# Inverse softmax sums spread by DMAs instead of TensorE, and value mixing paired, in a graph-attention stage

### Which function is being tuned?

```python
def gat_layer(x, graph, W, b):
    h = x @ W
    s = jnp.einsum('bnd,bmd->bnm', h, h) * graph
    s = jnp.where(s == 0.0, NEG_INF, s)
    a = jax.nn.softmax(s, axis=2)
    return jnp.einsum('bnm,bmd->bnd', a, h) + b
...
heads = jax.vmap(lambda W, b: gat_layer(flow_x, graph, W, b))(Wh, bh)
H, B, N, D = heads.shape
cat = jnp.moveaxis(heads, 0, 2).reshape(B, N, H * D)
x = jax.nn.leaky_relu(cat, negative_slope=0.01)
out = gat_layer(x, graph, W_out, b_out)
```

### What was edited?

The spreading products on TensorE, their diagonals on GpSimd, and ScalarE's copy of `o_ps` go. The SyncE queue instead stores four columns of inverse sums (128x4, transposed, so 512 single elements) to a line in HBM, waits, and loads that line back to all 128 partitions; each half has its own line, rows and semaphores. VectorE scales `o_ps` from PSUM by these rows, at steps 2 and 7 of its own count, where it scaled the copy at 4 and 8. TensorE mixes two quarters in every odd step and none in even ones; `head_out` moves to steps 0 and 6 and `make_u` to 2 and 4; in these steps they follow the scores. `misc` has five uses a pass, not seven. The low part of u moves on VectorE from steps 6 and 7 to 5 and 8, and on ScalarE the u parts, the bias and the copy of the values move to other steps. `w_now` and `o_norm` have two slots.

```diff
-                def spread(pe, p, at, half):
-                    pe.wait_ge(diag_ok, 2 * p + half + 1)
-                    pe.wait_ge(misc_used, at + SPREAD[half] + 1)
-                    for k in range(2):
-                        ins = nc.tensor.matmul(misc[:], ones_r[:], diag[:, k].rearrange("p j n -> p (j n)"),
-                                               start=(k == 0), stop=(k == 1))
-                    ins.then_inc(misc_ok, 1)
...
+                def spread(sp, slot, half, inverted, used, count):
+
+                    wait_apart(sp, att.rinv_ok, inverted)
+                    wait_apart(sp, att.av_used, used)
+                    sp.dma_start(rinv_line[half].rearrange("(j n) -> n j", j=4),
+                                 att.rinv[:, slot, 4 * half:4 * half + 4],
+                                 allow_slow_non_contiguous=True).then_inc(line_ok[half], 16)
+                    wait_apart(sp, line_ok[half], 16 * count)
+                    sp.dma_start(rinv_rows[:, half], rinv_line[half].partition_broadcast(P)).then_inc(rows_ok[half], 16)
...
+                    with sp.Fori(0, PASSES // 2) as i:
+                        for s in range(2):
+                            p = 2 * i + s
+                            spread(sp, 1 - s, 1, 2 * p + 1, 2 * p + 1, p + 1)
+                            spread(sp, s, 0, 2 * p + 2, 2 * p + 1, p + 1)
...
-                                    if j < 4:
-                                        att.mix_values(pe, 1 - s, 1, j, 2 * p, T * p - 1)
-                                    else:
-                                        if j == 4:
-                                            pe.wait_ge(values_ok, p + 1)
-                                        att.mix_values(pe, s, 0, j - 4, 2 * p + 1, T * p + 3)
-                                    if j in SPREAD:
-                                        spread(pe, p, at, j // 4)
-                                    elif j in CAT:
-                                        head_out(pe, p, at, j // 4)
-                                    elif j in U:
-                                        make_u(pe, at + j, j - 2, xx_next, p + 2)
-                                    elif j == 7:
-                                        project(pe, p, at, w_now[:, HID + 2:])
+                                    if j in (0, 6):
+                                        head_out(pe, 1 - s, p, at, j // 6)
+                                    elif j in (2, 4):
+                                        make_u(pe, at + U[j // 2 - 1], j // 2 - 1, xx_next, p + 2)
+                                    for quarter in (j % 4 - 1, j % 4) if j % 2 else ():
+                                        if j < 4:
+                                            att.mix_values(pe, 1 - s, 1, quarter, 2 * p, T * p - 1)
+                                        else:
+                                            if quarter == 0:
+                                                pe.wait_ge(values_ok, p + 1)
+                                            att.mix_values(pe, s, 0, quarter, 2 * p + 1, T * p + 3)
+                                    if j == 7:
+                                        project(pe, p, at, w_now[:, 1 - s, HID + 2:])
...
-                def keep_sum(a, n):
-
-                    a.wait_ge(att.av_ok, n + 2)
-                    nc.scalar.activation(o_raw[:], att.o_ps[:], ACT.Copy).then_inc(att.av_used, 1)
...
-                def normalise(v, p, use, half):
-                    v.wait_ge(att.av_used, 2 * p + half + 1)
-                    v.wait_ge(misc_ok, use + 1)
-                    nc.vector.tensor_tensor(o_norm[:], o_raw[:], misc[:], ALU.mult).then_inc(misc_used, 1)
+                def normalise(v, p, half):
+
+                    v.wait_ge(att.av_ok, 2 * p + half + 1)
+                    v.wait_ge(rows_ok[half], 16 * p + (16 if half else 1))
+                    nc.vector.tensor_tensor(o_norm[:, half], att.o_ps[:], rinv_rows[:, half], ALU.mult)\
+                        .then_inc(att.av_used, 1)
...
                                 for j in range(2, T + 2):
                                     g = T * p + j
-                                    if j == 4:
-                                        normalise(v, p, at + SPREAD[0], 0)
-                                    if j in (6, 7):
-                                        u_low(v, 2 * p + j - 3, 1 - s, j - 6)
-                                    if j == 8:
-                                        normalise(v, p, at + SPREAD[1], 1)
+                                    if j in (2, 7):
+                                        normalise(v, p, j // 7)
+                                    if j in (5, 8):
+                                        u_low(v, 2 * p + j // 3 + 2, 1 - s, j // 8)
                                     att.multiply(v, j % T, g)
```

More of the change, by code:

```diff
@@ L964, in heads @@
                 m_now = sb("m_now", [P, P], F32R, ctx=ctx)
-                w_now = sb("w_now", [P, HID + 2 + O], ctx=ctx)
+                w_now = sb("w_now", [P, 2, HID + 2 + O], ctx=ctx)
                 cat = sb("cat", [P, N], ctx=ctx)
[L967 to L971, removed]
+                o_norm = sb("o_norm", [P, 2, HN], ctx=ctx)
+                rinv_rows = sb("rinv_rows", [P, 2, HN], ctx=ctx)
+                rinv_line = nc.dram_tensor("rinv_line", (2, HN), F32, kind="Internal").ap()
                 positive = sb("positive", [P, HN], ctx=ctx)
                 part = sb("part", [P, HN], ctx=ctx)
[L974 to L977, removed]
+                (batch_ok, values_ok, m_ok, w_ok, xx_high, u_high, cat_ok, proj_ok, zeroed) = sems(
+                    ctx, "batch_ok", "values_ok", "m_ok", "w_ok", "xx_high", "u_high", "cat_ok",
+                    "proj_ok", "zeroed_h")
+                line_ok = sems(ctx, "line_ok0", "line_ok1")
+                rows_ok = sems(ctx, "rows_ok0", "rows_ok1")
                 block = ctx.enter_context(nc.Block())
@@ L980, in heads @@
                 PASSES = B * H
-                USES = 7
-                SPREAD, CAT = (0, 4), (1, 5)
-                U, PROJ = (2, 3), 6
+                USES = 5
+                CAT, U, PROJ = (0, 3), (1, 2), 4
                 PER_BATCH = 2 + USES * H
@@ L1015, in make_u, with head_out @@
                         .then_inc(misc_ok, 1)
-                def spread(pe, p, at, half):
-                    pe.wait_ge(diag_ok, 2 * p + half + 1)
-                    pe.wait_ge(misc_used, at + SPREAD[half] + 1)
-                    for k in range(2):
-                        ins = nc.tensor.matmul(misc[:], ones_r[:], diag[:, k].rearrange("p j n -> p (j n)"),
-                                               start=(k == 0), stop=(k == 1))
-                    ins.then_inc(misc_ok, 1)
-                def head_out(pe, p, at, half):
+                def head_out(pe, slot, p, at, half):
                     pe.wait_ge(w_ok, p + 1)
+                    pe.wait_ge(att.av_used, 2 * p + half + 1)
                     pe.wait_ge(misc_used, at + CAT[half] + 1)
-                    nc.tensor.matmul(misc[:], w_now[:, 0:HID], o_norm[:], start=True, stop=True).then_inc(misc_ok, 1)
+                    nc.tensor.matmul(misc[:], w_now[:, slot, 0:HID], o_norm[:, half], start=True, stop=True)\
+                        .then_inc(misc_ok, 1)
                 def project(pe, p, at, w):
@@ L1037, in project, with _ @@
                     ins.then_inc(misc_ok, 1)
+                def spread(sp, slot, half, inverted, used, count):
[6 more added lines that the diff above has]
+                    sp.dma_start(rinv_rows[:, half], rinv_line[half].partition_broadcast(P)).then_inc(rows_ok[half], 16)
+                @block.sync
+                def _(sp):
+                    sp.wait_ge(att.start_ok, 5)
+                    sp.wait_ge(zeroed, 2)
+                    with sp.Fori(0, PASSES // 2) as i:
[3 more added lines that the diff above has]
+                            spread(sp, s, 0, 2 * p + 2, 2 * p + 1, p + 1)
+                    p = PASSES
+                    spread(sp, 1, 1, 2 * p + 1, 2 * p + 1, p + 1)
+                    sp.wait_ge(rows_ok[0], 16 * p + 1)
+                    sp.wait_ge(rows_ok[1], 16 * p + 16)
                 @block.tensor
@@ L1081, in _ @@
                     for half in range(2):
-                        spread(pe, p, at + 2 * half - SPREAD[half], half)
-                        head_out(pe, p, at + 1 + 2 * half - CAT[half], half)
-                    project(pe, p, at + 4 - PROJ, w_now[:, HID + 2:])
+                        head_out(pe, 1, p, at + half - CAT[half], half)
+                    project(pe, p, at + 2 - PROJ, w_now[:, 1, HID + 2:])
                 def u_part(a, use, slot, k):
@@ L1089, in u_part, with add_bias @@
                     nc.scalar.activation(att.u[:, slot, halves(k)], misc[:], ACT.Copy, scale=-1.0).then_inc(u_high, 1)
-                def keep_sum(a, n):
-                    a.wait_ge(att.av_ok, n + 2)
```

(41 more changed lines are left out.)

### What does the profiler show before the change?

One profiled execution on the slowest core, in us unless ns is written; L12 is line 12 of the kernel. 1 busy time (PEld: TensorE's weight loads), 2 busy tenths in 40 slices (PEclk: granted clock), 3 DMA queues, 4 the chain that ended last, 5 costly groups with the idle time before them and its releaser, 6 DMA issues. The chain is left out here.

```text
span 2907.0 us, 45246 instructions
## 1 busy us (share of the span) xinstructions
PE 2639.0 (91%) x13002; PEld 1585.2 (55%) x13002; DVE 2372.0 (82%) x3670; ACT 1923.5 (66%) x3422; POOL 874.7 (30%) x907
## 2 busy tenths in 40 slices
PE   5989956899899999999989999999998998899588
PEld 4855535455555555555545555555555554555377
DVE  4267765799899899989989989998998996899822
ACT  4321142588788778878878878887887886677543
POOL 1000010444444344444434444443444444000100
PEclk9989978899999999999999999999999998899899
DMA  4000000000000000000000000000000000000001
GB/s 104 0 15 0 0 0 0 1 0 0 0 0 0 0 0 0 0 0 0 0 0 0 0 0 0 0 0 0 0 0 0 0 0 0 1 0 0 0 0 29
DMA packets 26301, 11.05 MB, mean 4 GB/s; under 512 B 23704, under 2 KB 25248, under 8 KB 26272
## 3 DMA queue, kind: packets, MB, share of 16 engines
q1 hardware_dynamic: 26272, 10.69, 1.6%
HBM read 8.59 MB, written 2.10 MB: 4 GB/s over the span
## 5 line engine op out<-in xcount | busy, mean ns | idle before, releaser
L937 ACT ACTIVATE scoreh<-scoreh,lowh 128x1024 f32<-128x1024 f32 x513 | 590.4, 1151 | 265.6 <-DVE lowh L924 257.3
L914 DVE TENSOR_TENSOR scoreh<-s_psh,adjs 128x1024 f32<-128x1024 f32 x514 | 627.0, 1220 | 99.6 <-PE s_psh L884 94.8
L924 DVE CUSTOM_DVE_ANT_0 scoreh<-scoreh,zeroh 128x1024 f32<-128x1024 f32 x513 | 689.3, 1344 | 0.0
L894 PEld LDWEIGHTS turnedh<-ident,scoreh 128*128 128x128 f32 x4096 | 469.7, 141 | 260.0 <-ACT prob_th L947 183.3
L894 PE MATMUL turnedh<-ident,scoreh 128*128 128x128 f32 x4096 | 544.3, 276 | 49.0 <-ACT prob_th L947 49.0
L904 PE MATMUL o_psh<-prob_th,valuesh 128*64 128x512 f32 x2064 | 557.8, 619 | 0.0
L947 ACT ACTIVATE prob_th<-turnedh 128x512 f32<-128x512 f32 x1024 | 546.0, 584 | 0.0
L883 PE MATMUL s_psh<-xx_hh,uh 128*128 (+1 forms) x1030 | 452.6, 439 | 1.4 <-DVE uh L1243 1.4
L884 PE MATMUL s_psh<-xx_lh,uh 128*128 (+1 forms) x1030 | 407.5, 396 | 0.0
L919 DVE TENSOR_SCALAR zeroh<-scoreh 128x1024 f32<-128x1024 f32 x514 | 363.9, 708 | 0.1
L1167 POOL TENSOR_TENSOR diag<-ident,rinv_split 128x512 fp32r<-128x512 f32 x260 | 272.8, 1071 | 18.6
(11 more groups left out here) (202 smaller groups left out, 3920.3 us busy)
## 6 DMA issues: line engine op xcount, KB each, us to landing
adjs<-in_adj SPq DMA_DIRECT2D x8, 512.0 KB, 7.2
res<-in_x SPq DMA_DIRECT2D x8, 256.0 KB, 4.9
out<-res SPq DMA_DIRECT2D x8, 256.0 KB, 2.6
w_heads<-in_L_gnn_Wh SPq DMA_DIRECT2D x2, 256.0 KB
w_rows<-in_L_gnn_weight SPq DMA_DIRECT2D x1, 512.0 KB, 4.8
w_rows<-in_L_gnn_weight SPq DMA_DIRECT2D x2, 256.0 KB, 5.6
wh_rows<-in_L_gnn_Wh SPq DMA_DIRECT2D x1, 256.0 KB
w_heads<-in_L_gnn_W_out SPq DMA_DIRECT2D x1, 256.0 KB
```

Source lines behind the costliest of these rows:

```text
L894: ins = nc.tensor.transpose(self.turned[k][:, m * P:(m + 1) * P], self.score[:, j % 4, c:c + P], ident[:])
L914: nc.vector.tensor_tensor(self.score[:, j % 4, :], self.s_ps[j % 2][:], adjs[:, j, :], ALU.mult)\
L924: nc.vector.tensor_tensor_reduce(self.score[:, j % 4, :], self.score[:, j % 4, :], self.zero[:, j % 2, :], 1.0, 3.0e38, ALU.add, ALU.min, ...
L937: nc.scalar.activation(self.score[:, j % 4, :], self.score[:, j % 4, :], ACT.Exp, scale=-1.0, bias=self.low[:, slot, j:j + 1], accum_out=s ...
```

### What were the times without the change?

| | |
|---|---|
| median of 3 runs | 2909.33 us (2907.47 to 2915.54) |
| the profiled execution's own time | 2909.11 us |
| its span | 2907.0 us |
| TensorE busy (matmul) | 2639.0 us, 91% |
| VectorE busy | 2372.0 us, 82% |
| ScalarE busy | 1923.5 us, 66% |
| GpSimd busy | 874.7 us, 30% |
| transposed tiles kept by ScalarE (L947) in the heads stage | from 539.0 to 2447.1 us |
| share busy from 600 to 700 us | TensorE 98.55%, VectorE 94.20%, ScalarE 80.39%, granted clock 1.00 |

### What did the forecast say?

The prediction took TensorE to set the pace in the heads stage, with VectorE close behind. It summed 72 + 40 - 51 = 61 us saved, from 2909 to about 2848 us, range 2790 to 2905 us.

### What happened to the run time?

New time over old: 1.0903, so slower.

The changed kernel took 3173.49 us (median of 4 runs, 3166.16 to 3181.55); the ratio to the kernel before is 1.0903 (95% interval 1.0865 to 1.0941). It is 9% slower, about 264 us over the 2909 us of before.

What follows compares the result with a forecast made beforehand.

Steps and rivals of the forecast that it cites:

- two spreading products a pass: On TensorE in the heads stage: dropping them saves 0.56 us each, two a pass over 64 passes, 72 us.
- joined mixes: On TensorE: mixing two quarters back to back saves 0.1 to 0.2 us at each of four joins a pass, about 40 us.
- two score buffers absorb some: On VectorE: scaling from PSUM and the earlier low part of u delay it, partly absorbed; 0.8 us a pass, 51 us charged.
- GpSimd loses work and may disturb VectorE less: On GpSimd: its diagonals go, 255.7 us in the window; not the bottleneck, so no saving was counted.
- The round trip takes 7 to 9 us and stays hidden in 13: Store, semaphore and broadcast of inverse sums take 7 to 9 us; sums are used some 13 us after inversion, so no cost.
- the forecast's own way to the other side: 512 four-byte pieces slow the store, the round trip outlasts 13 us, VectorE stalls 1.5 us a pass: about 2945 us; slower 0.13.

### Why was the prediction wrong?

The main cause of the 264 us: the change put two VectorE operations at steps where their inputs are not yet there, the scaling of the first half (needs the mix of the step before to end; 130.4 us of waiting in 57 places) and the first low part of u (needs ScalarE's copy; 145.5 us in 66 places). VectorE runs in program order, so everything behind them waits, and it became the engine that sets the pace. With each moved one step later and nothing else changed the kernel took 2970 us instead of 3173: 203 of the 264 us are these two positions. By the means of VectorE's groups that is about 120 us less waiting and about 98 us less time in which zero finding is held up by GpSimd (923 to 732 ns), since the positions also set which operations meet. With the DMAs left out as well, and so the normalising, the kernel took 2903 us, another 67 less and 6 below before. So the account in this order is 203 + 67 - 6 = 264 us; it hangs on the order, as leaving out the DMAs first gave only 8 us (one run). How much of the wait before the scaling comes of mixing two quarters together no run shows, as none undid the pairing.

- *TensorE is relieved by two spreading products a pass, 72 us, and by joined mixes, about 40 us.* The work did go: TensorE's instructions fell from 13002 to 12742, and a joined mix of two quarters takes 1.94 us where two single ones take 1.08 us each, 0.22 us a join, where 0.1 to 0.2 was estimated without a row for it. But as time only 6 us came of it: with both operations moved and the DMAs left out the kernel took 2903 us against 2909. The step from "TensorE has less to do" to "the stage is shorter by that much" failed. The engines feed each other in a ring, and the freed time turned into waiting (TensorE before its transposes, for ScalarE's copies, 107 us against 47, VectorE for scores 138 against 94). Why it did so there, uneven steps or something else, stays open.
- *VectorE runs a little ahead and two score buffers absorb some; 0.8 us a pass, 51 us, for the scaling and the earlier low part of u.* This is the step that failed outright. The places were named rightly, the size was off by four: moving both was worth 203 us, 3.2 us a pass. Score buffers don't help an engine that is stopped by something other than scores: in one pass of the trace VectorE idled 2.01 us before the scaling and 2.16 us before the low part of u, and the multiply behind each started at once, its scores ready. The two waits come to 4.3 us a pass, and VectorE's waiting for scores, the slack that was to absorb them, shrank only from 93.8 to 40.8 us.
- *GpSimd loses work and may disturb VectorE less.* It lost half its work, from 874.7 to 429.3 us, and disturbed more at the worst place: zero finding grew from 708 to 923 ns, the mask shrank from 1343 to 1227, in sum 51 us more. With GpSimd's projection addition cut to one column, which leaves out the projection's sum, the changed kernel fell by 100 us. The relief came with VectorE's operations at other steps: with both operations moved and the DMAs left out, mask and zero finding took 1225 and 708 ns against 1342 and 708 before, 60 us less over the stage, and VectorE's waiting rose by about 50 us.
- *The round trip takes 7 to 9 us and stays hidden in 13.* It took some 13 to 14 us: the 2 KB store alone 8.1 us (median) in the changed kernel and 9.9 with both operations moved. It was hidden all the same, but by the two waits: leaving the DMAs out of the changed kernel gave 8 us (one run, where that kernel's runs differ by 15), leaving them out after both moves gave 67. So the forecast's own way to the other side, a slow store, was half right: slow, but not what made this kernel slow. The Trainium skill (DMA: Bandwidth & Descriptors, section "Rules for kernel authors") states that a strided last dimension becomes one descriptor per element; the trace agrees, as the 70,177 more packets under 512 B than before are 544 for each of the 129 stores of 512 elements, with the loads that follow them.

### What carries over to other kernels?

When an operation moves on an in-order engine, price the wait of that operation at its new place: read from the trace when its last input will be ready and when the engine gets there, and count everything behind it. Work taken from the busiest engine of a ring of engines is worth its time only until the next engine's program stops it; check that one before adding up what was removed. And a wait can cover another: take it away, and see what it hid before calling the rest free.

### What did the runs show of the hardware?

- Storing 512 single elements of four bytes from 128 partitions to HBM took 8.1 us (median), and 9.9 us with both operations moved and 10.6 us with only the low part of u moved, against 4.7 us for loading 256 KB back.
- Shortening one GpSimd addition from 512 to 1 column took VectorE's zero finding from 923 to 688 ns on average, and with it collisions with a second, unchanged GpSimd addition. The shortened addition itself still took 1.145 us (median; 0.189 at the least), where at full length it took 2.220 (1.269 at the least): it was held up by VectorE in turn.
- TensorE's granted clock over 602.5 to 2400 us was 1.00 before, 0.96 after, 0.98 with both operations moved and 0.99 with the DMAs left out too: it fell with TensorE's busy time in that stretch (1728.6, 1498.7, 1610.6 and 1645.9 us). It went with the waits here; no run separates what it cost.
